# A Mamba-style block with an FFN: norm and Silu of z in one ScalarE operation, sums kept by channel tile, another first row and another last quarter

## The diff under test

Rows of the head, the middle and the end of the kernel change, and all tables of places are new.

- z: VectorE makes `zshift` = -mean*rstd (128x4), ScalarE does Silu(rstd*x + zshift) out of `xin`, TensorE transposes, VectorE copies out of PSUM (`zcopy`). GpSimd's `znorm` is gone.
- `acc` holds one bank for each channel tile; gate, residual and the sums of the next batch go tile by tile.
- First row of batch 0: TensorE spreads row 0 of B over the partitions, VectorE multiplies it with u (`bu`), GpSimd with delta (`direct`), and the scan reads that from SBUF; no `dut`, `bx_t` or `dbu` for these four units.
- The last batch takes 12 states for all four tiles, then four states (HOLD) tile by tile, with four rows of 512 columns held in free buffers.
- Batch 0: the first projection goes in two chunks as their loads land; of the 12 taps of the convolution ScalarE and GpSimd do three; the Silu table is loaded ahead.

```diff
     def unit_of(k):
-        b, r = k // UB, k % UB
-        if b < END:
-            return b, r // ET, r % ET
-        return (b, r // EA, r % EA) if k < UA else (b, k - UA, EA)
+        if k < UA:
+            return k // UB, k % UB // ET, k % ET
+        return END, KEEP + (k - UA) % HOLD, (k - UA) // HOLD
...
# GpSimd
-                elif kind == "znorm":
...
-                    nc.gpsimd.tensor_scalar(zs[:, j], xin[:, b % 2, j], zmv[:, j, 0:1], zrs[:, j:j + 1], ALU.subtract,
-                                            ALU.mult).then_inc(z_normed, 1)
+                if kind == "tap":
...
+                    nc.gpsimd.tensor_tensor(work[:, j, DC - 1:], work[:, j, DC - 1:], prod[:, j, :L - DC + 1],
+                                            ALU.add).then_inc(tap_added, 1)
+                elif kind == "direct":
...
+                    nc.gpsimd.tensor_tensor(bu[:, j], bu[:, j], delta[:, 0, j], ALU.mult).then_inc(direct_ready, 1)
# ScalarE
+                elif kind == "hold":
...
+                    for t in range(TT):
+                        nc.scalar.activation(held_row(j)[:, t], du_t[:, b % 2, t], ACT.Copy,
+                                             scale=bt[:, b % 2, t, DR + KEEP + j:DR + KEEP + j + 1]).then_inc(
+                                                 bx_held, 1)
                 elif kind == "zsilu":
-                    act.wait_ge(zt_done, k + 1)
-                    nc.scalar.activation(zs[:, j], bank_of["zt", b, j][:], ACT.Silu).then_inc(zs_ready, 1)
+                    act.wait_ge(z_shift, b + 1)
+                    if b and j == 0:
+                        act.wait_ge(y_gated, ET * b)
+                    nc.scalar.activation(zs[:, j], xin[:, b % 2, j], ACT.Silu, bias=zshift[:, j:j + 1],
+                                         scale=zrs[:, j:j + 1]).then_inc(z_gate, 1)
# VectorE
                 if k < ET:
-                    if k == 0:
-                        dve.wait_ge(bt_ready, 1)
-                    dve.wait_ge(dut_ready, k + 1)
-                    for t in range(TT):
-                        nc.vector.tensor_scalar(bx_t[:, 0, t, e * P:(e + 1) * P], du_t[:, 0, t, e * P:(e + 1) * P],
-                                                bt[:, 0, t, DR:DR + 1], None, ALU.mult).then_inc(bx_first, 1)
+                    dve.wait_ge(direct_ready, k + 1)
...
-                nc.vector.tensor_tensor_scan(state[:, k % SST], decay[:, k % SDA], dbu[k % SDBU][:], 0.0, ALU.mult,
+                nc.vector.tensor_tensor_scan(state[:, k % SST], decay[:, k % SDA],
+                                             bu[:, k] if k < ET else dbu[k % SDBU][:], 0.0, ALU.mult,
                                              ALU.add).then_inc(scanned, 1)
...
+                elif kind == "zshift":
...
+                    nc.vector.scalar_tensor_tensor(out=zshift[:], in0=zmv[:, :, 0], scalar=-1.0, in1=zrs[:],
+                                                   op0=ALU.mult, op1=ALU.mult).then_inc(z_shift, 1)
+                elif kind == "zcopy":
+                    dve.wait_ge(zt_done, k + 1)
+                    nc.vector.tensor_copy(zs[:, j], bank_of["zt", b, j][:]).then_inc(zs_ready, 1)
...
+                elif kind == "bu":
...
+                    nc.vector.tensor_tensor(bu[:, j], bank_of["brow", 0, 0][:], u[:, j], ALU.mult).then_inc(bu_ready, 1)
...
                 elif kind == "gate":
...
+                    dve.wait_ge(zs_ready, k + 1)
+                    dve.wait_ge(summed, units_until(b, j))
+                    nc.vector.tensor_tensor(acc[j][:], acc[j][:], zs[:, j], ALU.mult).then_inc(y_gated, 1)
# TensorE
-                nc.tensor.matmul(sum_tile(k, t), u[:, e, t * P:(t + 1) * P], d_diag[:, e], ...
+                    pe.wait_ge(x1_ready, ET * (b - 1) + e + 1)
+                nc.tensor.matmul(acc[e][:, t * P:(t + 1) * P], u[:, e, t * P:(t + 1) * P], d_diag[:, e], ...
```

More of the change, by code:

```diff
@@ new lines @@
+    dict(conv=(-60.5, -52.5, -50.5, -45.5), xproj0=(-33.5,), xproj=(-33,), bt=(-27,), dt=(-26.5, -22.5, -16.5, -12),
+         dut=(-14.5, -13.5, -8.5, -2.5), zt=(38.04, 38.5, 45, 51.5), x1t=(74.5, 75.5, 79.5, 93.5),
+         ffn0=(95, 96, 99, 106.5), ffn=(95.01, 96.01, 99.01, 106.51)),
+    dict(conv=(-60.5, -58, -54.5, -45.5), xproj0=(-34.5,), xproj=(-34.49,), dt=(-32.5, -21.5, -18.5, -8.5),
+         dut=(-20.5, -16.5, -6.5, -3.5), bt=(-15.5,), zt=(28.5, 35.5, 46.5, 47.5), x1t=(65.5, 69.5, 79.5, 94.5),
+         ffn0=(97, 97.02, 97.04, 97.06), ffn=(97.01, 97.03, 97.05, 104.5)),
@@ new lines @@
+    dict(conv=(-58, -49, -46, -41), usilu=(-32.98, -32.96, -32.94, -32.93), xproj=(-26,), bt=(-25,),
+         dt=(-24.99, -21, -12.99, -8), dut=(-13, -12.98, -7.99, -1), zrstd=(20,), zsilu=(31, 31.01, 31.03, 31.05),
+         x1t=(81, 82, 85, 95), rstd=(87.01,)),
+    dict(conv=(-56, -53, -48, -39), usilu=(-32.98, -32.96, -32.94, -32.93), xproj=(-32.92,), dt=(-25, -15, -13, -2),
+         dut=(-14.99, -12.99, -1, -0.99), bt=(-11,), zrstd=(21.01,), zsilu=(26, 26.01, 26.03, 26.05),
+         x1t=(74, 84, 85, 97), rstd=(91,)),
@@ L62 @@
[L62 to L65, removed]
+    dict(tap=(-20, -19, -18, -17, -16, -15, -14, -13, -12), dt=(-11, -10, -4, -3), bu=(-9, -7, -5, -2),
+         soft=(-8, -6, -1, 0), zstat=(3, 4, 6, 7), zshift=(21,), zcopy=(36, 39, 47.01, 53), gate=(64, 67, 69, 70.03),
+         x1=(64.01, 67.01, 69.02, 70.04), stats=(71, 71.01, 71.02, 72), wmean=(80.01, 80.02, 80.03, 80.04),
+         ffn=(100.01, 101, 102.01, 102.02)),
@@ new lines @@
+    dict(tap=(-59.99, -55, -54, -52, -51, -50, -49.99, -47, -46, -45, -44, -40), dt=(-27, -23.99, -17, -12),
+         soft=(-24, -19, -11.99, -7), zstat=(-1, 2, 6.01, 6.02), zshift=(23,), zcopy=(38.03, 38.04, 44.01, 51),
+         gate=(64, 64.02, 65.02, 66.01), x1=(64.01, 65.01, 66, 66.02), stats=(72, 72.01, 77, 79),
+         ffn=(95, 96, 99, 106.01)),
+    dict(tap=(-58.99, -58.97, -58, -53, -52, -51, -50, -49, -48, -45, -44, -43), dt=(-28, -22, -19, -9),
+         soft=(-26, -20, -17, -7), zstat=(1, 4.01, 4.02, 7), zshift=(14.01,), zcopy=(33.01, 35.01, 46, 48),
+         gate=(63, 63.02, 66, 67.01), x1=(63.01, 63.03, 66.01, 67.02), stats=(76.01, 77, 77.01, 85),
+         ffn=(97, 97.01, 97.02, 104.01)),
@@ L70 @@
-    dict(du=(-27, -26.99, -21, -9), znorm=(20.01, 20.02, 20.03, 22), bias=(67, 74, 84, 90)),
-    dict(du=(-23, -22.99, -13, -12), znorm=(18, 18.01, 18.02, 18.03), bias=(72, 76, 86, 97)),
-    dict(du=(-30, -28, -27.99, -10), znorm=(19, 19.01, 19.02, 19.03), bias=(52, 53, 54, 55, 63)),
+    dict(tap=(-11, -10, -9), du=(-8, -6, -4, -2), direct=(-7, -5, -3, -1), factor=(None, 1, 14, 24, 36, 47, 58, 69),
+         bias=(95, 95.01, 95.02, 95.03)),
+    dict(du=(-24, -19, -13, -8), bias=(92, 92.01, 92.02, 100)),
@@ L81 @@
-    dict(conv=(1, 1, 0, 1), xproj0=(1,), bt=(0,), dt=(1, 0, 1, 0), dut=(0, 0, 1, 1), zt=(0, 1, 0, 1),
-         x1t=(1, 1, 1, 1, 1)),
+    dict(xproj0=(0,), bt=(1,), zt=(1, 0, 1, 0), x1t=(1, 1, 0, 1), wmean=(1,), ffn0=(1, 1, 1, 0)),
+    dict(conv=(0, 1, 0, 1), xproj0=(0,), bt=(0,), dt=(1, 0, 0, 1), dut=(1, 1, 0, 0), zt=(1, 0, 0, 1),
+         x1t=(0, 0, 1, 0), ffn0=(0, 0, 1, 1)),
+    dict(conv=(0, 1, 0, 0), xproj0=(1,), dt=(0, 1, 1, 0), dut=(0, 0, 1, 1), bt=(0,), zt=(1, 0, 1, 1),
+         x1t=(0, 1, 0, 1), ffn0=(1, 0, 1, 0)),
@@ L83 @@
+    dict(conv=(0, 1, 0, 1), xproj0=(0,), dt=(0, 1, 0, 0), bt=(1,), dut=(1, 1, 0, 1), zt=(0, 1, 1, 0),
+         x1t=(1, 1, 1, 1), ffa=(0,)),
 ]
@@ L118, in ssm_ffn_kernel @@
     NG = NS // GROUPS
+    HOLD = 4
+    KEEP = NS - HOLD
     EA = ET - 1
-    UA = UB * (NB - 1) + EA * NS
     WA = EA * P
@@ L129, in ssm_ffn_kernel @@
     END = NB - 1
+    UA = UB * END + ET * KEEP
+    SEL = 1
+    assert SBX == HOLD - 1 and SDBU == 2
     pe_at = schedule(UB, PE_AT, steps=2)
@@ L142, in unit_of, with scaled, units_until @@
     def unit_of(k):
-        b, r = k // UB, k % UB
-        if b < END:
-            return b, r // ET, r % ET
-        return (b, r // EA, r % EA) if k < UA else (b, k - UA, EA)
[L149 to L153, removed]
-    def row_end(r):
[L157 to L181, removed]
+        if k < UA:
+            return k // UB, k % UB // ET, k % ET
+        return END, KEEP + (k - UA) % HOLD, (k - UA) // HOLD
+    def row_end(r):
+        return ET * r
+    def scaled(k):
+        return k + 1 - ET
+    def units_until(b, e):
+        return UB * b + UB - ET + e + 1 if b < END else UA + HOLD * (e + 1)
+    early = [(0, 0), (1, 0), (0, 1), (1, 1), (2, 0), (2, 1), (0, 2), (1, 2), (2, 2), (3, 0), (3, 1), (3, 2)]
     with ExitStack() as ctx:
@@ L232, in ssm_ffn_kernel @@
         warm = state[:, 0]
+        bu = h_t[:].rearrange("p j c t -> p j (c t)")
         dbu = [ctx.enter_context(nc.psum_tensor(f"dbu{i}", [P, L], F32)) for i in range(SDBU)]
-        acc = [ctx.enter_context(nc.psum_tensor(f"acc{i}", [P, DI], F32)) for i in range(TT)]
+        acc = [ctx.enter_context(nc.psum_tensor(f"acc{i}", [P, L], F32)) for i in range(ET)]
```

(142 more changed lines are left out.)

191 lines of the change are left out of this document (72 added, 119 removed).

## The program it belongs to

```python
# x (4, 512, 512), ctx (4, 512, 256); per batch, L = 512 positions, DI = 512 channels, 16 states a channel
z = layernorm(x)                                  # (L, DI): the norm runs along the channels
xc = causal_conv4(ctx @ in_proj_w.T) + conv_b     # (DI, L)
u = silu(xc)
dt_lo, Bm, Cm = split(x_proj_w @ u, [16, 16, 16]) # each (16, L)
delta = softplus(dt_proj_w @ dt_lo + dt_proj_b)   # (DI, L)
for t in range(L):                                # a scan along the positions, for each of 16 states n
    state = state * exp(delta[:, t] * A) + delta[:, t] * u[:, t] * Bm[:, t]
    y[:, t] = (state * Cm[:, t]).sum(n)
y = (y + D * u) * silu(z).T
x = x + y.T
out = x + layernorm(x) @ (sum(factors) / sqrt(8)) + bias
```

## Baseline

| | |
|---|---|
| median of three runs | 523.23 us (521.14 to 523.77) |
| profiled execution, its own time | 523.52 us |
| its span in the trace | 521.7 us |
| TensorE busy | 438.7 us (84%), mean granted clock 0.935 |
| VectorE busy | 416.7 us (80%) |
| ScalarE busy | 414.9 us (80%) |
| GpSimd busy | 401.9 us (77%) |
| time with the DMA queues | 37.30 MB, mean 71 GB/s |

### Profiler output for the unedited kernel

The page is one execution under the profiler, slowest core; times in us unless marked ns, Lnnn a source line. Parts: engine busy times, 40 slices in busy tenths (PEclk is TensorE's granted clock), DMA queues, the critical chain, the costliest instruction groups (busy, mean ns, idle before and its releaser), DMA issues. The chain is left out here.

```text
span 521.7 us, 7690 instructions
## 1 busy us (share of the span) xinstructions
PE 438.7 (84%) x2654; PEld 323.2 (62%) x2654; DVE 416.7 (80%) x483; ACT 414.9 (80%) x721; POOL 401.9 (77%) x316
## 2 busy tenths in 40 slices
PE   8673986896869898799978898898986996999995
PEld 3133965666756665667756666755775874777672
DVE  3467898785969999668889999647899896599964
ACT  2567879668999687697799878688989999699950
POOL 0133689987995687996898488958999499899971
PEclk9855898997999999898999999899999799899998
DMA  8685151562652000000352000000172000000002
GB/s 280 121 328 134 26 82 40 82 191 54 161 82 82 0 21 21 1 21 1 143 242 82 0 23 22 0 21 0 37 310 82 2 20 21 20 1 23 0 2 80
DMA packets 13462, 37.30 MB, mean 71 GB/s; under 512 B 1568, under 2 KB 1696, under 8 KB 11376
## 3 DMA queue, kind: packets, MB, share of 16 engines
q1 hardware_dynamic: 9168, 28.84, 14.9%
q0 software_dynamic: 3696, 7.34, 8.6%
q10 hardware_dynamic: 560, 0.64, 0.3%
HBM read 32.49 MB, written 4.33 MB: 71 GB/s over the span
## 5 line engine op out<-in xcount | busy, mean ns | idle before, releaser
L404 POOL TENSOR_TENSOR prod<-state,c_row 128x512 f32<-128x512 f32 x256 | 323.8, 1319 | 71.1 <-DVE state L587 60.3
L587 DVE TENSOR_TENSOR_SCAN state<-decay,dbu 128x512 f32<-128x512 f32 x256 | 298.9, 1207 | 62.8 <-PE dbu L705 34.6
L705 PE MATMUL dbu<-ident,bx_t 128*128 128x128 f32 x1024 | 167.7, 289 | 38.6 <-ACT bx_t L466 16.4
L477 ACT ACTIVATE decay<-delta,a_neg 128x512 f32<-128x512 f32 x256 | 170.6, 713 | 14.5 <-DVE state L587 14.0
L466 ACT ACTIVATE bx_t<-du_t,bt 128x512 f32<-128x512 f32 (+2 forms) x316 | 174.3, 624 | 2.9 <-PE dbu L705 2.6
L705 PEld LDWEIGHTS dbu<-ident,bx_t 128*128 128x128 f32 x1024 | 121.8, 147 | 88.1 <-DVE state L587 27.7
L734 PE MATMUL acc<-ident,prod 128*128 128x128 f32 x960 | 151.6, 282 | 15.2 <-POOL prod L404 14.7
L734 PEld LDWEIGHTS acc<-ident,prod 128*128 128x128 f32 x960 | 117.2, 146 | 22.3 <-POOL prod L404 19.8
L806 PE MATMUL spare<-w_ffn,h_t 128*128 128x512 f32 x96 | 44.7, 596 | 0.2 <-ACT zs L504 0.2
L411 POOL TENSOR_TENSOR work<-delta,u 128x512 f32<-128x512 f32 x16 | 20.2, 1280 | 17.4 <-DVE delta L615 17.4
L416 POOL TENSOR_SCALAR zs<-xin,zmv,zrs 128x512 f32<-128x512 f32 x16 | 33.4, 2098 | 0.1
(11 more groups left out here) (84 smaller groups left out, 339.7 us busy)
## 6 DMA issues: line engine op xcount, KB each, us to landing
c_row<-c_scratch SPq DMA_DIRECT2D x16, 1024.0 KB, 6.5
w_ffn<-factors POOLq DMA_DIRECT2D x7, 1024.0 KB, 9.1
xin<-x SPq DMA_DIRECT2D x4, 1024.0 KB, 6.6
out<-xin SPq DMA_DIRECT2D x16, 256.0 KB, 2.0
ctx_t<-ctxT SPq DMA_DIRECT2D x3, 512.0 KB, 4.3
w_ffn<-factors SPq DMA_DIRECT2D x1, 1024.0 KB, 10.0
ctx_t<-ctxT ACTq DMA_DIRECT2D x1, 512.0 KB, 5.8
w_in<-winT SPq DMA_DIRECT2D x1, 512.0 KB, 5.3
```

The lines of the kernel that those rows point to most:

```text
L404: nc.gpsimd.tensor_tensor(prod[:, k % SPR], state[:, k % SST], c_row[:, n], ALU.mult).then_inc(multiplied, 1)
L477: nc.scalar.activation(decay[:, k % SDA], delta[:, b % 2, e], ACT.Exp, scale=a_neg[:, e, n:n + 1]).then_inc(decay_ready, 1)
L587: nc.vector.tensor_tensor_scan(state[:, k % SST], decay[:, k % SDA], dbu[k % SDBU][:], 0.0, ALU.mult, ALU.add).then_inc(scanned, 1)
L705: last = nc.tensor.transpose(dbu[k % SDBU][:, t * P:(t + 1) * P], tile, ident[:])
```

## Measured

The edit saved 3.1% of the run time.

The changed kernel takes 506.61 us (505.72 to 507.67), against 523.5 us of the kernel before beside it: a ratio of 0.9687 (95% interval 0.965 to 0.9724), 16.9 us less. The profiled execution spans 505.5 us.

A forecast was written before the change was run, and what follows sets the result against it. The prediction took no engine alone as the bound, but a chain of waits passing between all four. Its terms of 10, 5, 6 and 3 us, together 24, took 523 to 499 us, range 484 to 514.

The forecast's parts named there:

- Head: Start of batch 0: with the direct row the four first scans follow delta instead of multiplications and a transpose; 5 us.
- Norm of z: Each batch: GpSimd's norm of z goes, VectorE gains 16 copies, some in idle time; 2 to 3 us net, 10 in all.
- Last batch: ScalarE's rows, cut into 384 and 128 columns, become 64 whole pieces at 0.62 us, 14 us less work; 6 us gained.
- Gates: Between batches: the block of eight VectorE operations is spread among scans tile by tile; 1 us a boundary, 3 in all.
- The way to end slower: VectorE's added copies limit each batch, freed GpSimd time becomes waiting, six late FFN products lengthen the end; about 527 us.

## Looking back

### Why the prediction was right in its direction and its range

The time fell inside the range, 506.6 us against the forecast 499 us, but the sum was made up otherwise than forecast. The head, third of the four terms in size, was the largest, and the other three together, forecast at 19 us, brought about 6. That the range held is in part luck: the head's surplus made up for part of what the others lacked.

**The main cause is the head**, the work ahead of and among the first scans: loads split, three taps taken off VectorE, the Silu table ahead, batch 1's first projection put behind it, and the direct first row. The new head put alone into the old kernel takes 512.23 us against 522.87, 10.6 of the 16.9 us. In the traces scan 8 starts 12.5 us earlier (48.8 instead of 61.3 us). From there to scan 192 the kernels are alike (334.6 us before, 334.2 with the new head alone, 335.5 after), and behind it the changed kernel needs 121.2 us instead of 125.8.

**Head, forecast 5 us: right mechanism, half the size.** I costed the direct first row alone. With it undone the changed kernel takes 514.5 us, so it is worth 6.6 (by the spans of the two traces) to 7.9. I left out what the same tables do ahead of it: the copy of the small projection (`xdbl`) came at 25.29 us before and at 18.44 after. Part of that is an order that the profile before shows and that I didn't read: TensorE, taking its stages in the order of the program, did batch 1's first projection ahead of batch 0's second and waited for its load until 18.12 us. In the old kernel with the new z path alone, whose head is the same, that load came 3.8 us later still, and the first scan started 3.9 us later. The split loads, the shared taps, the early Silu table and the order were not undone one by one, and TensorE's granted clock, at its lower level for 31 us of the old head and 17 of the new, was not separated from them.

**Norm of z, forecast 10 us net: by an estimate the term that was mis-sized.** That GpSimd's block of 8.2 us a batch stops the scans is right: four such operations a batch put back as idle work cost 15.4 us. But I let most of the copies fall into VectorE's idle time. Doubling the 16 copies cost 8.9 us for 10.9 us of work, so most of it is paid, and the Silu with scale and bias out of SBUF added 3.1 us to ScalarE (12.3 us, from 9.2). 15.4 less 8.9, less up to 3.1, leaves an estimate of 3.4 to 6.5 us in place of 10. No run settles the net. The old z path, put by hand into the changed kernel, costs 12.8 us; the new one, put by hand into the old kernel with the new head, costs 6.7 (518.9 against 512.2 us). If places by hand cost the same on both sides, half the difference is the path's worth, an estimate of 3 us. It shows most in batch 0: scan 8 to 40 takes 59.4 us with the new head alone, 53.4 in the changed kernel, and 57.0 with the work put back on GpSimd.

**Last batch, forecast 6 us: nearly.** From scan 192 on the kernel needs 121.2 us instead of 125.8, 4.6 less. From scan 240 to scan 255 it took 28.0 us in every run with the old order of the last batch, whatever its head and z, and 22.1 to 23.5 us in every run with the new one. The 0.62 us that I took for a whole piece of a row was the time of `decay`; a piece took 0.64, which changes little. What I left out of the sum, and named only as a way to end slower, is the end: 16.5 us behind the last scan's start instead of 14.6.

**Gates, forecast 3 us: seen at one boundary of three.** Before, gate and residual stood in one block of eight operations, and the longest times there from one scan's start to the next were 6.7, 7.8 and 7.3 us; after, none is above 4.7. The first of these blocks, in the kernel before:

```profile
162.36 0.70 DVE L629 TENSOR_TENSOR acc<-acc,zs 128x512 f32<-128x512 f32 x1
...
167.08 0.69 DVE L638 TENSOR_TENSOR xin<-acc,xin 128x512 f32<-128x512 f32 x1
167.69 2.32 DVE L587 TENSOR_TENSOR_SCAN state<-decay,dbu 128x512 f32<-128x512 f32 x2
```

But the first eight scans of batches 1, 2 and 3 took 21.2, 19.4 and 19.2 us before and 21.4, 19.2 and 14.0 after: only the last boundary gained. And batches 1 and 2 as a whole take 2.4 and 2.2 us longer. The FFN of a batch now waits for its last channel tile, and behind it 9.2 us (in batch 1) and 12.9 us (in batch 3) pass from one scan's start to the next. The first of these, in the kernel after:

```profile
220.49 1.22 DVE L610 TENSOR_TENSOR_SCAN state<-decay,dbu 128x512 f32<-128x512 f32 x1 [0.18 <-PE dbu L732]
...
227.54 0.75 DVE L692 SCALAR_TENSOR_TENSOR xin<-spare,xrs,xin 128x512 f32<-128x512 f32 x1 [2.68 <-PE spare L832]
...
229.65 2.32 DVE L610 TENSOR_TENSOR_SCAN state<-decay,dbu 128x512 f32<-128x512 f32 x2
```

Yet pulling the products apart gave 507.4 us, no gain. What takes the 4.6 us of batches 1 and 2 back wasn't found. VectorE's load fits it, 105.9 us of work in batch 2 instead of 100.0, but that was not separated, and two executions of the same code differed by 2.4 us in one batch.

**The way to end slower**, VectorE as the limit of each batch, was perhaps half true: work added to VectorE was paid to 0.8, and it is the busiest engine of batch 2 (105.9 of 119.0 us), but ScalarE and TensorE are close behind (104.6 and 104.1), so that it sets the pace there is not shown. It could not outweigh a head twice as large as forecast.

### What to carry to other kernels

Look at the head first when a redesign touches it: in the traces here GpSimd waited 17 us and VectorE 9 us in it with no other work to hide behind, so 12.5 us gained there brought 10.6 at the end, while 33 us taken off one of four evenly loaded engines brought a few by the estimates above. In a pipeline of evenly loaded engines price moved work at what the receiving engine pays (here 0.8 of it on VectorE, 0.47 on GpSimd), not at what falls into its idle time, and take such a price for the kernel in which it was measured: with the old norm's load back on GpSimd, VectorE's copies and the dearer Silu cost only 2.6 us. On an engine that takes its stages in program order, look for a later batch's stage that stands before the first batch's path.

### What the hardware showed that I had not expected

- A scan with both inputs in SBUF and a GpSimd multiplication beside it took turns. The one that began first took its usual time (the scan from 29.91 us 1.21, the multiplication from 34.29 1.26); the other was recorded longer and ended 1.05 to 1.08 us after the first one's end, so the scans from 31.69 and 34.43 took 1.58 and 2.20 us and the multiplications from 30.08, 32.15 and 35.51 2.11 to 2.18. The scans that read `dbu` in PSUM stay at 1.2 us beside GpSimd. The timelines of GpSimd and VectorE after:

```profile
30.08 2.11 POOL L432 TENSOR_TENSOR work<-delta,u 128x512 f32<-128x512 f32 x1 [1.49 <-DVE delta L654]
32.15 2.17 POOL L429 TENSOR_TENSOR h_t<-h_t,delta 128x512 f32<-128x512 f32 x1
34.29 1.26 POOL L432 TENSOR_TENSOR work<-delta,u 128x512 f32<-128x512 f32 x1
35.51 2.18 POOL L429 TENSOR_TENSOR h_t<-h_t,delta 128x512 f32<-128x512 f32 x1
```

```profile
31.69 1.58 DVE L610 TENSOR_TENSOR_SCAN state<-decay,h_t 128x512 f32<-128x512 f32 x1
...
34.43 2.20 DVE L610 TENSOR_TENSOR_SCAN state<-decay,h_t 128x512 f32<-128x512 f32 x1 [1.16 <-POOL h_t L429]
```

  The Trainium skill's page "SBUF — State Buffer", section "Who interferes with whom", says that a VectorE instruction with two SBUF inputs contends with a GpSimd instruction that reads SBUF, and that one with at most one SBUF input, outside the 2-port modes, does not; the trace agrees, 2.2 us against 1.2. Over the four scans of the direct row it took back about 2.4 us (1.58, 2.20 and 2.21 us instead of 1.21).
- A ScalarE Silu out of SBUF with a scale and a bias for each partition took 803 ns, with a bias alone (`u`) 710, out of PSUM with neither 596.
- GpSimd's TENSOR_SCALAR with two scalars for each partition took 2076 to 2098 ns on 128x512 (the norm before, the work put back), longer than its TENSOR_TENSOR on the same shape (1280), although it reads one tensor less.
